# Moving the transposes of the tile four slots back ahead of the score in each attention slot

**Profile.** How to read it: one execution, slowest core, us unless ns; L and a number is a source line. 1 busy time by engine, 2 the same in 40 slices (tenths; PEclk the granted TensorE clock), 3 DMA queues, 4 the chain that set the end, 5 groups by cost and what they waited for, 6 DMA issues and landing times.

```text
span 1511.9 us, 28047 instructions
## 1 busy us (share of the span) xinstructions
PE 1488.7 (98%) x7572; PEld 1085.8 (72%) x7572; DVE 1186.4 (78%) x3008; ACT 862.5 (57%) x1954; POOL 456.4 (30%) x584
## 2 busy tenths in 40 slices
PE   7989999999999999999999999999999999999997
PEld 6866676776766766767767666766668888878886
DVE  6788998999999989989999999999976653444413
ACT  4566676676776776766767676776743422222212
POOL 0033443443444434434434444544420000000000
PEclk9999999999999999999999999999999999999999
DMA  8733223233233233232334233232232210010000
GB/s 298 262 95 95 71 68 97 66 79 86 66 83 83 67 85 80 69 96 66 77 88 129 69 87 101 68 89 78 53 102 84 68 56 1 1 55 0 28 0 28
DMA packets 109961, 120.08 MB, mean 79 GB/s; under 512 B 36944, under 2 KB 79824, under 8 KB 109904
## 3 DMA queue, kind: packets, MB, share of 16 engines
q1 hardware_dynamic: 109616, 118.58, 27.9%
q10 hardware_dynamic: 288, 0.79, 0.2%
HBM read 97.30 MB, written 21.95 MB: 79 GB/s over the span
## 4 chain that ended last, share of the span: by engine, by line
PE 97%; DVE 2%; DMA 1%; ACT 0%; issue 0%; DVEq 0%
PE banks L431 17%; PE banks L433 16%; PE banks L432 16%; PE banks L534 15%; PE banks L520 14%; PE banks L543 4%; PE banks L509 2%; PE banks L512 2%; PE banks L511 2%; PE banks L513 2%; PE banks L510 2%; PE banks L452 1%; PE banks L565 1%; PE banks L555 1%; PE banks L442 0%; PE banks L573 0%
## 5 line engine op out<-in xcount | busy, mean ns | idle before, releaser
L838 ACT ACTIVATE prob_t<-banks 128x512 f32<-128x512 f32 x512 | 306.2, 598 | 202.3 <-PE banks L520 202.1
L882 ACT ACTIVATE prob<-banks,negmax 128x512 f32<-128x512 f32 x512 | 353.2, 690 | 85.3 <-DVE negmax L1344 49.6
L1344 DVE TENSOR_REDUCE negmax<-banks 128x1 f32<-128x512 f32 x512 | 348.9, 685 | 53.8 <-PE banks L433 49.6
L966 POOL TENSOR_TENSOR w_neg<-below,w_neg 128x256 f32<-128x256 f32 x384 | 320.3, 834 | 125.5 <-DVE w_pos L1083 96.1
L520 PE MATMUL banks<-ident,prob 128*128 128x128 f32 x2048 | 306.3, 272 | 1.8 <-ACT prob_t L838 1.8
L520 PEld LDWEIGHTS banks<-ident,prob 128*128 128x128 f32 x2048 | 254.2, 140 | 70.4 <-issue 2.4
L431 PE MATMUL banks<-kv_lo,qe_hi 128*128 (+1 forms) x512 | 252.3, 493 | 1.1 <-DVE qe_lo L1032 1.1
L534 PE MATMUL banks<-prob_t,c_now 128*64 128x512 f32 x1024 | 233.8, 598 | 0.5 <-ACT prob_t L838 0.3
L433 PE MATMUL banks<-kv_hi,qe_hi 128*128 (+1 forms) x512 | 200.9, 392 | 0.0
L432 PE MATMUL banks<-kv_hi,qe_lo 128*128 (+1 forms) x512 | 200.6, 392 | 0.0
L966 POOL TENSOR_TENSOR w_neg<-below,minus 128x256 f32<-128x256 f32 x64 | 47.3, 739 | 503.6 <-DVE above L1073 503.6
(11 more groups left out here) (144 smaller groups left out, 2201.2 us busy)
## 6 DMA issues: line engine op xcount, KB each, us to landing
m_now<-m_rows SPq DMA_DIRECT2D x64, 512.0 KB, 3.5
inv_sum<-inv_row SPq DMA_DIRECT2D x128, 128.0 KB, 3.0
m_rows<-m_st SPq DMA_DIRECT2D x16, 512.0 KB, 4.7
w_in<-w_ffn_dram SPq DMA_DIRECT2D x64, 128.0 KB, 2.8
c_now<-c_rows SPq DMA_DIRECT2D x64, 128.0 KB, 3.9
dq<-w_out SPq DMA_DIRECT2D x64, 128.0 KB, 2.5
dq_in<-dq SPq DMA_DIRECT2D x22, 256.0 KB, 2.8
wn_in<-wq_nope_dram SPq DMA_DIRECT2D x16, 256.0 KB, 3.4
```

Source lines behind the costliest of these rows:

```text
L838: act.activation(m["prob_t"][:, u, s, :, t * P:(t + 1) * P], bank(4 + tau % 2).rearrange("p (j q) -> p j q", j=TB), ACT.Copy).then_inc(pro ...
L882: act.activation(m["prob"][:, tau, :], bank(tau % 4), ACT.Exp, bias=m["negmax"][:, tau:tau + 1], accum_out=m["rowsum"][:, u, tau:tau + 1]) ...
L966: pool.tensor_tensor(m["w_neg"][:, :], m["below"][:, i, :], m["minus1"][:, :] if i == 0 else m["w_neg"][:, :], ALU.add).then_inc(pool_step, 1)
L1344: dve.tensor_reduce(m["negmax"][:, tau:tau + 1], bank(tau % 4), AX_X, ALU.max, negate=True).then_inc(max_done, 1)
```

**Timings so far.**

- median of 3 runs: 1514.03 us (1513.77 to 1514.17)
- profiled execution: 1513.71 us, span 1511.9 us
- TensorE matmuls busy: 1488.7 us, 98%
- TensorE weight loads busy: 1085.8 us, 72%
- VectorE busy: 1186.4 us, 78%
- ScalarE busy: 862.5 us, 57%
- chain that ended last: TensorE 97%, VectorE 2%
- mean granted TensorE clock: 0.999

**Task.**

```python
scores = einsum('bhqd,bhkd->bhqk', q, k) / sqrt(192)     # q, k: 192 wide, 512 x 512 scores for each head
attn = softmax(scores, axis=-1)
o = einsum('bhqk,bhkv->bhqv', attn, v)
out = einsum('bhsv,Hv->bsH', o, Wo) + bo                 # summed over the 32 heads
...
x = x + layernorm(attention(layernorm(x)))
h = silu(x_n @ dq1.T) * (x_n @ dq2.T); x = x + layernorm(h @ dq3.T)   # dq*: quantised to NF4 and back
```

**Modification.** The call that issues the four transposes of the tile four slots back, with their two waits, moves from behind the score matmuls of the slot to ahead of them and of their wait. The transposes' own wait, `exp_done` of at least `k - 3`, is the value that the score waits for too. All instructions, tiles and banks stay; ScalarE's and VectorE's streams are unchanged.

```diff
                     if first and tau == 2:
                         pe.wait_ge(proj_split, 3 * B)
                         pe.wait_ge(c_done, B)
+                    if not (first and tau < 4):
+                        transposes(k - 4, (tau + 4) % 8)
                     if not (isinstance(k, int) and k < 4):
                         pe.wait_ge(exp_done, k - 3)
                     tok = bass.ds((n // PAIRS) * S, S)
                     three(bank(t), (m["qe_hi"][:, s, t * P:(t + 1) * P], m["qe_lo"][:, s, t * P:(t + 1) * P]),
                           (m["kv_hi"][:, tok], m["kv_lo"][:, tok])).then_inc(score_psum, 1)
-                    if not (first and tau < 4):
-                        transposes(k - 4, (tau + 4) % 8)
                     if tau == 4 and not first:
                         for j in range(TB):
                             attend(n - 1, 1 - u, j)
```

**Estimate beforehand.** The prediction took TensorE, 97% of the chain of waits, to bound the kernel. Neighbours -1, waits in plain steps 0 and side steps +2 gave +1 us on 1514.0: 1515.0 us, range 1509 to 1519.5.

**After the run.** The edit cost 3.9% of the run time.

| | before | after |
|---|---|---|
| median, beside the change | 1513.92 us | 1573.11 us (1570.47 to 1574.38) |
| ratio after to before | | 1.039, 95% interval 1.0378 to 1.0402 |
| profiled span | 1511.9 us | 1572.6 us |
| PE busy | 1488.7 us, 98% | 1502.0 us, 96% |
| DVE busy | 1186.4 us | 1194.3 us |

What follows compares the result with a forecast made beforehand.

Steps and rivals of the forecast that it cites:

- Moving the transposes 0.7 us earlier leaves more than 2 us of slack: Plain steps: slot 5's exponential is done by 603.94, its transposes start at 607.10, so no new wait: 0 us.
- The sixteen attend instructions may start behind a score without an extra delay of 0.1 us: Neighbours around attend, 63 steps: 0 to -6 us, likeliest -1, as the delay was expected to follow attend.
- In 11 steps with side work the wait for the split of the queries grows: TensorE's wait, 4.6 us in all, grows by up to 0.45 us each: 0 to +5 us, likeliest +2.
- The strongest way to the other side: Side waits grow in full, attend gains nothing or loses 0.05 us a step: 1522 us at worst; slower had chance 0.30.

Runs made afterwards that it cites:

- the first run: All eight slots swapped, VectorE's two additions of slot 4 put behind the maximum of slot 5 in the 53 steps without side work: 1561.25 us, ratio 1.0315.
- the second run: All eight slots swapped, slot 4's additions behind the maximum of slot 5 in 53 plain steps, additions 3 and 4 behind that of slot 6: 1555.01 us, ratio 1.0275.

**Why the prediction was wrong: one ring of engines had 0.29 us of slack, and the move used 1.10.**

The main cause: in each step the transposes in slot 0 need a PSUM bank that ScalarE empties behind an exponential, which waits behind VectorE's longest block. From the score of slot 4 to the moment when that bank is free pass 8.70 us before and 8.76 after. Before, TensorE had 8.99 us of its own work between the two points; with the transposes ahead of the score it has 7.89, since one set of transposes left the stretch at its head and one score at its tail. The 0.92 us that are missing are TensorE's wait, once a step. In the profiled executions, 60.7 us apart, the 44 steps that follow the first attend make 41.6 us (0.94 on a step of 16.0). The last 19 steps make 15.7, where the same wait comes 18 times (8.6 us listed) beside a new one of attend for a sum on VectorE (4.2 us). The stretch ahead of them makes 3.4, of which 1.9 are a granted clock of 0.50 (1.2 GHz), to which it fell there within a wait of 3.6 us for such a copy. With the move in slots 0 and 4 only, the kernel took 1569.2 us; with the move in the six others only, 1516.8; with all eight slots moved and just one copy on ScalarE put ahead of one exponential, 1524.4 (before 1513.7 in each case).

The prediction's points:

- **Moving the transposes 0.7 us earlier leaves more than 2 us of slack; no new wait arises: 0 us. Wrong, and this step made the miss.** It took the exponential of slot 5 (done 603.94) and its transposes (607.10) and looked only at the data that the transposes read. That wait indeed never came. The transposes have a second wait, for the bank: `probt_done` of at least `k - 1`, the copy of the tile two back. Its slack could be read from the trace before: the copy that started at 603.93 and took 0.59 us ended 0.29 us ahead of the transposes at 604.81. That is less than the 0.69 us of one score, and the prediction put this wait at nothing without looking at it.
- **The moved instructions were timed against a VectorE and a ScalarE held in place.** They aren't: their work starts at the scores. The score of slot 4 now comes behind a set of transposes, so everything that follows from it comes later as seen from TensorE. Slot 0 alone cost 33.4 us (0.52 a step); moving slot 4 too, whose transposes have no wait of their own there, brought the cost of the two to 55.5 us.
- **The sixteen attend instructions may start behind a score without an extra delay of 0.1 us, but the delay will follow them: likeliest -1 us, at most -6. Right.** The delay did follow: attend started 0.33 us behind the score's last matmul (612.39 to 612.72), where others start 0.23 behind it. Transposes, attend and score took 4.91 us of the step before (596.51 to 601.42), and score, attend and transposes 4.87 after (611.85 to 616.72), so about 2.5 us less in 63 steps. With the six other slots moved, the 44 plain steps together took 1.0 us less, but attend still stood behind transposes there, so that run doesn't test this point.
- **In 11 steps with side work the wait for the split of the queries grows: likeliest +2 us, at most +5. Inside the bounds, place wrong.** With the move in all slots but 0 and 4 the last 19 steps took 3.9 us more, but the wait for the split did not grow (4.3 us, before 4.6; with all slots moved 3.0). New was attend's wait for VectorE's add of the value product, 4.1 us.
- **The strongest way to the other side was put at 1522 us.** It listed costs of neighbours and of the side steps, and no bank that is filled and emptied in turn; the measured 1573.1 us lie 51 us above it.

Two notes of the Trainium skill bear on this. Its page "Perfetto Trace Analysis", section "Optimization Strategy" (under "Identifying Performance Opportunities"), says that a gap that repeats on the engine that should be saturated can mean too few buffers in SBUF or PSUM for the next tile. The trace agrees as far as it goes: in each of the 44 plain steps the transposes wait 0.92 us for the copy out of one of their two banks. An earlier copy closed that gap with the same two banks; whether a third bank would wasn't tried. Its page "PSUM — Partial Sum Buffer", section "Engine vs sequencer instructions", says that ScalarE's and VectorE's queues are strict FIFO. The run with the copy put ahead agrees: the copy of a tile whose transposes started at 617.48 and took 0.60 us began only at 620.02, behind an exponential that waited 1.74 us, and with the two exchanged 48.7 us came back.

What stays open: in two runs with all slots moved, VectorE did two additions (0.87 us) behind the maximum of slot 5. The wait in slot 0 fell to 0.13 us as foretold, but the kernel gained only 12 and 18 us in place of 45 and 48, for delays came up one to three slots later. Counted from the start of one set of transposes to the next, against the unblocked distances, the first run's step of 16.69 us has 0.12 us extra in slot 0, 0.44 in slot 1, 0.12 in slot 2 and 0.03 in slot 3. The second run's step of 16.67 us has 0.12, 0.05, 0.21 and 0.32. Less the 0.04 around attend, these are nearly the whole growth. The traces show which instructions were late (the maxima of slots 6 and 7, the product `ctx`). Why the second run's steps of 16.67 and 16.45 us alternate wasn't found, and no run shows an order of VectorE's work that clears all of the delays.

**What to carry to other kernels.**

Moving an instruction ahead of another in one engine's stream has two sides: what is moved must be ready sooner, and what it passes comes later, with all that other engines hang on it. For each wait of the moved instruction, the one for a free buffer above all, read from the trace when its releaser ended and take the smallest slack; then follow the releaser back to the same engine, and count which instructions enter or leave the stretch between the two ends. In a ring of engines the loss a step is the fixed length of the ring less the work left in the stretch; a chain that is 97% one engine says nothing of how near the next ring is.

**What was unexpected of the hardware.**

- A set of four transposes that had to wait for its semaphore took 0.41 us up to the next score, against 0.35 unblocked: its first weight load (0.14 us) is no longer hidden behind a matmul. Short waits thus cost about 0.06 us more than their gap. The set right behind attend took 0.42 us too, without a wait (616.30 to 616.72).
- TensorE started no matmul from 90.3 to 94.3 us. Its granted clock fell meanwhile to 0.50 (1.2 GHz; the other level is 2.4 GHz), and the matmuls behind this gap stood 0.43 us apart in place of 0.23, up to about 98.6 us. Before, it started none from 91.4 to 93.6 us at that place, and the clock stayed at 1.00.
- The order of f32 transposes and split score matmuls cost nothing measurable: a score and its transposes took 1.13 us from start to start in either order, and 16 attend instructions 3.58 us whether a score or a set of transposes followed.
